# Attention: the product of probabilities and values as one plain fp32 matmul instead of three fp32r ones

**Trace summary.** The page is one execution under the profiler, slowest core; times in us unless marked ns, Lnnn a source line. Parts: engine busy times, 40 slices in busy tenths (PEclk is TensorE's granted clock), DMA queues, the critical chain, the costliest instruction groups (busy, mean ns, idle before and its releaser), DMA issues. The chain is left out here.

```text
span 931.8 us, 16551 instructions
## 1 busy us (share of the span) xinstructions
PE 827.5 (89%) x5183; PEld 710.9 (76%) x5183; DVE 748.7 (80%) x1584; ACT 534.5 (57%) x1079; POOL 352.4 (38%) x404
## 2 busy tenths in 40 slices
PE   4898999999668989998898999999985899999995
PEld 3776788888556867877776777777763699999995
DVE  5775888888888998898987988889877578888882
ACT  2113332222246877777676877767773177777772
POOL 2100222223344555455445455445300334444422
PEclk9898999999779999999999999999999599999998
DMA  6001011110100010000100100000006378798832
GB/s 215 1 1 34 18 51 51 51 51 1 45 1 1 24 46 1 1 18 8 46 1 2 40 0 0 1 1 1 1 2 224 119 223 229 184 265 223 226 75 23
DMA packets 24251, 58.36 MB, mean 63 GB/s; under 512 B 5160, under 2 KB 11696, under 8 KB 23664
## 3 DMA queue, kind: packets, MB, share of 16 engines
q1 hardware_dynamic: 18128, 48.56, 15.7%
q0 software_dynamic: 5760, 7.87, 5.5%
q10 hardware_dynamic: 288, 1.05, 0.4%
HBM read 51.43 MB, written 6.03 MB: 62 GB/s over the span
## 5 line engine op out<-in xcount | busy, mean ns | idle before, releaser
L1058 ACT ACTIVATE PT_hi<-bank 128x384 fp32r<-128x384 f32 (+1 forms) x128 | 70.2, 548 | 83.1 <-PE bank L1167 83.0
L1051 ACT ACTIVATE probs<-probs,exp_rtotal 128x384 f32<-128x384 f32 (+1 forms) x128 | 85.6, 669 | 27.7 <-DVE exp_rtotal L1343 25.8
L1325 DVE TENSOR_REDUCE negmax<-bank 128x1 f32<-128x384 f32 (+1 forms) x128 | 78.8, 615 | 26.5 <-PE bank L1158 23.2
L1044 ACT ACTIVATE probs<-bank,exp_bias,r 128x384 f32<-128x384 f32 (+1 forms) x128 | 92.1, 720 | 4.1 <-issue 2.3
L1336 DVE TENSOR_TENSOR PT_lo<-bank,PT_hi 128x384 fp32r<-128x384 f32 (+1 forms) x128 | 78.9, 616 | 16.3 <-ACT PT_hi L1058 13.7
L1609 POOL DMA_INDIRECT out_x<-d_y_rows,d_scatter_index x30 | 50.8, 1693 | 92.4 <-DVE d_y_rows L1824 87.9
L972 POOL TENSOR_TENSOR r<-means,c_minus_half 128x6 f32<-128x6 f32 x32 | 46.0, 1438 | 101.9 <-DVE means L1287 101.9
L1167 PE MATMUL bank<-ident,probs 128*128 128x128 f32 x448 | 72.6, 279 | 12.4 <-ACT probs L1051 12.1
L1805 DVE TENSOR_TENSOR d_w_lo<-d_w_raw,d_w_hi 128x1024 fp32r<-128x1024 f32 x60 | 73.4, 1226 | 7.4 <-ACT d_w_hi L1638 6.8
L963 POOL TENSOR_TENSOR squares<-q_rows 128x512 f32<-128x512 f32 x32 | 34.3, 1073 | 99.9 <-ACT kv_rows L1014 98.9
L88 PE MATMUL bank<-d_hT_of_slot_hi,d_w_lo 128*128 128x256 f32 x240 | 69.7, 290 | 2.7 <-DVE d_hT_of_slot_lo L1815 2.7
(11 more groups left out here) (270 smaller groups left out, 2883.2 us busy)
## 6 DMA issues: line engine op xcount, KB each, us to landing
d_w_raw<-in_wd SPq DMA_DIRECT2D x60, 512.0 KB, 4.7
b_w_raw<-in_wb SPq DMA_DIRECT2D x17, 384.0 KB, 3.0
c_w_raw<-in_wqkv SPq DMA_DIRECT2D x4, 1024.0 KB, 5.0
c_wo_raw<-in_wo SPq DMA_DIRECT2D x4, 512.0 KB, 3.9
ctxT_raw<-in_ctxT ACTq DMA_DIRECT2D x2, 512.0 KB, 6.9
x<-in_x SPq DMA_DIRECT2D x2, 512.0 KB, 7.0
h_rows<-h SPq DMA_DIRECT2D x2, 512.0 KB, 5.2
out_x<-x SPq DMA_DIRECT2D x1, 1024.0 KB, 7.9
```

Of the source, the lines that this page charges most:

```text
L1044: act.activation(probs[:, slot, 0:keys], banks[slot][:, 0:keys], ACT.Exp, bias=bias[:, slot:slot + 1], scale=r[:, b % 4, n % 2, n // 2:n / ...
L1051: act.activation(probs[:, slot, 0:keys], probs[:, slot, 0:keys], ACT.Copy, scale=rtotal[:, slot:slot + 1]).then_inc(s["probs_ready"], 1)
L1058: act.activation(PT[0][:, n // 4, 0:kt, n // 2 % 2, j * P:j * P + P], banks[2 + j][:, 0:kt * P].rearrange("p (k n) -> p k n", k=kt), ACT.C ...
L1325: v.tensor_reduce(negmax[:, slot:slot + 1], banks[slot][:, 0:keys], AX_X, ALU.max, negate=True).then_inc(s["negmax_done"], 1)
```

**Starting point.**

| what | before |
|---|---|
| time, median of 3 runs | 926.83 us (924.64 to 933.23) |
| the profiled execution: time / span | 933.9 us / 931.8 us |
| busy in the span: TensorE, VectorE, ScalarE, GpSimd | 827.5, 748.7, 534.5, 352.4 us |
| the 429 us from 275 to 704, which hold the attention's units: TensorE, VectorE, ScalarE, GpSimd busy | 389.37, 370.75, 314.40, 199.47 us |
| mean granted TensorE clock in that stretch | 0.97 of full |
| `V_lo` on VectorE, 300 to 690 us | 28 times, 10.5 us |

**Reference program.**

```python
k_full = jnp.concatenate([k_ctx, k], axis=1)
v_full = jnp.concatenate([v_ctx, v], axis=1)
k_full = jnp.repeat(k_full, rep, axis=2)
v_full = jnpp_repeat = jnp.repeat(v_full, rep, axis=2)
...
scores = jnp.einsum('blhd,bmhd->bhlm', q, k_full) * scale + mask
probs = jax.nn.softmax(scores, axis=-1)
out = jnp.einsum('bhlm,bmhd->blhd', probs, v_full)
out = out.reshape(B, L, NUM_HEADS * HEAD_DIM)
return out @ wo
```

**Patch.**

`V` and `PT` become single fp32 buffers. ScalarE copies V straight from the projection's PSUM bank to its place in `V`, before q and K; `kv_rows` keeps K alone and becomes `k_rows`. ScalarE's copy of the transposed probabilities writes `PT` whole. VectorE no longer writes `V_lo` and `PT_lo`. TensorE takes each of the value product's key tiles as one fp32 matmul (512 columns for three of them, 256 for the fourth) in place of three fp32r ones, and waits for the one copy.

```diff
-        V = pair("V", [P, 4, 2, 2, HD])
+        V = sb("V", [P, 4, 2, 2, HD], F32)
...
-        PT = pair("PT", [P, 2, 4, 2, S])
+        PT = sb("PT", [P, 2, 4, 2, S], F32)
...
-            def copy(g, j, two=banks[4:6]):
+            def copy(g, b, j, two=banks[4:6]):
...
-                at_least(act, s["v_lo"], n - 1)
+                at_least(act, s["pv_done"], (g - 3) * 2)
+                kv_of = two[1][:].rearrange("p (c m n) -> p c m n", c=2, m=2)
+                act.activation(V[:, b % 4, :, j, :], kv_of[:, :, 1, :], ACT.Copy).then_inc(s["v_copied"], 1)
                 act.activation(qs[:, j], two[0][:], ACT.Copy).then_inc(s["q_copied"], 1)
-                act.activation(ks[:, j], two[1][:], ACT.Copy).then_inc(s["copied"], 1)
-
-            def v_hi(g, b, j):
-                at_least(act, s["pv_done"], (g - 3) * 2)
-                act.wait_ge(s["copied"], g * 2 + j + 1)
-                vv = ks[:, j].rearrange("p (c n) -> p c n", c=2)[:, :, HD:2 * HD]
-                act.activation(V[0][:, b % 4, :, j, :], vv, ACT.Copy).then_inc(s["v_hi"], 1)
+                act.activation(ks[:, j].rearrange("p (c n) -> p c n", c=2), kv_of[:, :, 0, :],
+                               ACT.Copy).then_inc(s["copied"], 1)
...
-                act.activation(PT[0][:, n // 4, 0:kt, n // 2 % 2, j * P:j * P + P],
+                act.activation(PT[:, n // 4, 0:kt, n // 2 % 2, j * P:j * P + P],
                                banks[2 + j][:, 0:kt * P].rearrange("p (k n) -> p k n", k=kt),
-                               ACT.Copy).then_inc(s["pT_hi"], 1)
+                               ACT.Copy).then_inc(s["pT_ready"], 1)
...
                     at = slice(P if kt == 3 else 0, S)
-                    ins = product(pe, out[:, :, at], both(V, ALL, b % 4, kt // 2, kt % 2),
-                                  both(PT, ALL, half, kt, ALL, at), kt == 0, kt == 3, shared=True)
+                    ins = pe.matmul(out[:, :, at], V[:, b % 4, kt // 2, kt % 2], PT[:, half, kt, :, at],
+                                    start=kt == 0, stop=kt == 3, skip_group_check=True)
...
-            def v_lo(g, b, j):
-                v.wait_ge(s["v_hi"], g * 2 + j + 1)
-                vv = ks[:, j].rearrange("p (c n) -> p c n", c=2)[:, :, HD:2 * HD]
-                v.tensor_tensor(V[1][:, b % 4, :, j, :], vv, f32(V[0][:, b % 4, :, j, :]),
-                                ALU.subtract).then_inc(s["v_lo"], 1)
...
-            def pT_lo(g, n):
-                u, j, kt = g * UNITS + n, n % 2, keys_of(n % 2) // P
-                v.wait_ge(s["pT_hi"], u + 1)
-                at = (ALL, n // 4, slice(0, kt), n // 2 % 2, slice(j * P, j * P + P))
-                v.tensor_tensor(PT[1][at], banks[2 + j][:, 0:kt * P].rearrange("p (k n) -> p k n", k=kt),
-                                f32(PT[0][at]), ALU.subtract).then_inc(s["pT_lo"], 1)
...
             def step(g, b, n, kv):
-                if n and lies(g):
-                    pT_lo(g, n - 1)
-                if n == 0 and lies(g - 1):
-                    pT_lo(g - 1, UNITS - 1)
                 ahead(row_max, g, b, n + 2)
                 ahead(row_sum, g, b, n + 1)
```

More of the change, by code:

```diff
@@ L875, in attention @@
         qs = sb("q_rows", [P, 2, NQ], F32)
-        ks = sb("kv_rows", [P, 2, 4 * HD], F32)
+        ks = sb("k_rows", [P, 2, 2 * HD], F32)
         sq = sb("squares", [P, NQ + 2 * HD], F32)
@@ L907, in attention @@
             means_done r_ready roped rope_added qk_ready
-            qk_turned qkT_hi qkT_lo v_hi v_lo scores_ready negmax_done bias_ready exp_done rtotal_done
-            probs_ready p_turned pT_hi pT_lo pv_done oT_hi oT_lo out_half_done out_done out_added"""
+            qk_turned qkT_hi qkT_lo v_copied scores_ready negmax_done bias_ready exp_done rtotal_done
+            probs_ready p_turned pT_ready pv_done oT_hi oT_lo out_half_done out_done out_added"""
         s = {n: sem("c_" + n) for n in names.split()}
@@ L929, in rope @@
             for src, at, table, m in ((qs[:, j], slice(0, NQ), 0, REP),
-                                      (ks[:, j, 2 * HD:3 * HD], slice(NQ, NQ + HD), 1, 1)):
+                                      (ks[:, j, HD:2 * HD], slice(NQ, NQ + HD), 1, 1)):
                 a, o1, o2 = heads(src), heads(t1[:, at]), heads(t2[:, at])
@@ L963, in squares @@
                 p.tensor_tensor(sq[:, 0:NQ], qs[:, j], qs[:, j], ALU.mult).then_inc(s["squared"], 1)
-                kk = ks[:, j].rearrange("p (c n) -> p c n", c=2)[:, :, 0:HD]
-                p.tensor_tensor(sq[:, NQ:].rearrange("p (c n) -> p c n", c=2), kk, kk,
-                                ALU.mult).then_inc(s["squared"], 1)
+                p.tensor_tensor(sq[:, NQ:], ks[:, j], ks[:, j], ALU.mult).then_inc(s["squared"], 1)
             def inverse_root(g, b, j):
@@ L1052, in divide, with pT_copy @@
                                scale=rtotal[:, slot:slot + 1]).then_inc(s["probs_ready"], 1)
-            def pT_hi(g, n):
+            def pT_copy(g, n):
                 u, j, kt = g * UNITS + n, n % 2, keys_of(n % 2) // P
@@ L1057, in pT_hi @@
                 at_least(act, s["pv_done"], g * 2 + n // 4 - 1)
-                act.activation(PT[0][:, n // 4, 0:kt, n // 2 % 2, j * P:j * P + P],
+                act.activation(PT[:, n // 4, 0:kt, n // 2 % 2, j * P:j * P + P],
                                banks[2 + j][:, 0:kt * P].rearrange("p (k n) -> p k n", k=kt),
-                               ACT.Copy).then_inc(s["pT_hi"], 1)
-            copy(0, 0)
+                               ACT.Copy).then_inc(s["pT_ready"], 1)
+            copy(0, 0, 0)
             norm.scalar_hi(act, 1)
[L1064 to L1067, removed]
+            copy(0, 0, 1, first_banks[0, 1])
+            copy(1, 1, 0, first_banks[1, 0])
             qkT_hi(0, 0, 0)
             qkT_hi(0, 0, 1)
-            copy(1, 1, first_banks[1, 1])
+            copy(1, 1, 1, first_banks[1, 1])
             exp(0, 0, 0)
@@ L1085, in step @@
                         qkT_hi(g + 1, b + 1, 0)
-                        v_hi(g + 1, b + 1, 0)
-                        v_hi(g + 1, b + 1, 1)
                     if b == 1 and lies(g):
@@ L1090, in step @@
                 if n == 3 and lies(g + 2):
-                    copy(g + 2, 0)
+                    copy(g + 2, b + 2, 0)
                 if n == 4 and lies(g - 1):
@@ L1096, in step @@
                 if n == 7 and lies(g + 2):
-                    copy(g + 2, 1)
+                    copy(g + 2, b + 2, 1)
                     if b == 1 and lies(g + 3):
@@ L1100, in step @@
                 if lies(g):
-                    pT_hi(g, n)
+                    pT_copy(g, n)
                 ahead(divide, g, b, n + 1)
@@ L1163, in turn_p @@
                 pe.wait_ge(s["probs_ready"], u + 1)
-                at_least(pe, s["pT_hi"], u - 1)
-                at_least(pe, s["pT_lo"], u - 1)
+                at_least(pe, s["pT_ready"], u - 1)
                 for k in range(kt):
@@ L1172, in values @@
                 if 0 in key_tiles:
-                    pe.wait_ge(s["pT_hi"], g * UNITS + 4 * half + 4)
-                    pe.wait_ge(s["pT_lo"], g * UNITS + 4 * half + 4)
-                    pe.wait_ge(s["v_lo"], g * 2 + 2)
+                    pe.wait_ge(s["pT_ready"], g * UNITS + 4 * half + 4)
+                    pe.wait_ge(s["v_copied"], g * 2 + 2)
                     at_least(pe, s["oT_hi"], g * 2 + half)
@@ L1368, in _ @@
             norm.vector_lo(v, 1)
-            v_lo(0, 0, 0)
-            v_lo(0, 0, 1)
             add_rope(0, 0, 0)
@@ L1414, in step @@
                         add_out(g - 2, b - 2)
-                    if lies(g + 1):
-                        v_lo(g + 1, b + 1, 0)
-                        v_lo(g + 1, b + 1, 1)
                 if n == 6 and lies(g + 2):
```

**Estimate beforehand.** TensorE, busy for 389 of the attention's 429 us, was taken to bound the stage, with VectorE close behind at 371. 21 us more against 28 less made some 8 us faster: 919 us, range 902 to 938.

**After the run.** The kernel now needs 0.82% more time.

The changed kernel takes 936.77 us (median of 17 runs, 935.18 to 941.25) against 929.41 us for the kernel before, measured beside it (17 runs, 924.64 to 933.39). The ratio is 1.0082, with a 95% interval of 1.0063 to 1.0102: slower by 0.8%.

A forecast was written before the change was run, and what follows sets the result against it.

The forecast's parts named there:

- What the product costs: Attention's value product on TensorE: plain fp32 matmuls in place of three fp32r ones cost some 21 us more.
- The first fp32r matmul behind a transpose: Value product on TensorE: it starts its successor late, so a few of the 21 us come back.
- What the lighter VectorE gives back: Attention: without PT_lo (78.9 us) and V_lo (some 12 us) on VectorE, TensorE's waits shrink by 25 to 30 us.
- its queue no longer lags: VectorE in attention, at about 280 of 429 us: key and kT_lo waits almost go, softmax waits halve.
- The four waits it added up: TensorE's attention waits, about 38 us: scaled keys 17.1, kT_lo 2.7, softmax chain 18.1.
- the idea of the prediction: Attention: taking a quarter of VectorE's work away shortens TensorE's waits, by 25 to 30 us.
- The prediction's way to slower: Attention waits set by ScalarE and GpSimd stay, 21 us come on top: 947 us; slower by over 1% had 0.18.

The follow-up runs named there:

- the other block moved: Changed kernel with VectorE's rope-and-key-scaling block for the first tile put ahead of its step's row maximum: 938.79 us, ratio 1.0073 to the kernel before.

**Why the prediction was wrong.**

It forecast a gain of some 8 us, to 919 us in a range of 902 to 938. The kernel lost some 7 us: its 936.77 us lie inside the range, which was wide enough, but on the other side of the kernel before.

The main cause of the outcome: one plain fp32 matmul takes longer on TensorE, which sets the end, than the three fp32r matmuls it replaces, and VectorE's saved work was not what TensorE waited for. The changed kernel with its product taken again as three fp32r matmuls, still without any low halves, took 925.9 us, 0.6% under the kernel before, where the changed kernel is 0.8% above it.

- **What the product costs: right in kind, a third too large, and its price came out by luck.** The prediction put 21 us on TensorE, from 0.88 us for a 512-column fp32 matmul against 0.69 us for three fp32r ones. By the starts the four products of a half (four units) cost 0.47 to 0.50 us more, 15 to 16 us over all 128. The first fp32r matmul behind a transpose had made its successor late, which the prediction had named and not taken off. The 0.88 us came from a row of sixteen records of 256 columns in 7.19 us, read as 0.44 us for each matmul. The program issues eight matmuls there, since a plain fp32 matmul leaves two records (the value product's 128 left 256), so one took 0.90 us; and TensorE had half its clock in that stretch, 1.2 GHz (start:end, length, busy time, granted clock, DMA share, GB/s):

```profile
732.80:740.00 7.20, 7.20 (x18) 0.50 0.63 205
```

  At full clock that makes 0.45 us, as an estimate: the two misreadings cancel. The trace after has some 0.86 us for 512 columns (half of 1.72) against 0.23 for one fp32r matmul. The Trainium skill, in "FP8 and Floating Point Precision", section "TensorE Precision Notes", says that true FP32 takes four passes through the array; the trace agrees roughly, with a ratio of 3.7, if one fp32r matmul is taken for one pass, which no run here shows.
- **What the lighter VectorE gives back: the step that failed.** The prediction said that with VectorE at about 280 of 429 us "its queue no longer lags", and that 25 to 30 us of TensorE's waits would go. The four waits it added up went from 37.9 to 32.4 us: the one for kT_lo nearly went, as it had said (2.7 to 0.5), the softmax's went from 18.1 to 14.5 and not to half, and the largest, for the scaled keys, from 17.1 to 17.4. With PT_lo alone put back on VectorE the changed kernel took 940.36 us, ratio 1.0088 to the kernel before, not to be told from 1.0082 without it.
- **Why the waits stayed.** They come from a chain that begins and ends on TensorE and goes through a fixed place in VectorE's program. The timeline of all engines in the changed kernel, around one such wait:

```profile
505.37 0.23 PE L1149 MATMUL bank<-above_bf,ident_bf 128*128 128x128 bf16 x1
...
505.63 0.69 DVE L1308 TENSOR_REDUCE negmax<-bank 128x1 f32<-128x512 f32 x1 [2.75 <-PE bank L1149]
...
506.31 1.04 POOL L963 TENSOR_TENSOR squares<-q_rows 128x512 f32<-128x512 f32 x1 [3.59 <-ACT k_rows L1014]
506.36 1.01 DVE L1312 TENSOR_TENSOR exp_bias<-negmax,r 128x1 f32<-128x1 f32 x1
...
507.37 1.24 DVE L1279 TENSOR_TENSOR qk<-rope_cos,rope_sin 128x640 f32<-128x640 f32 x1
...
508.53 0.34 DVE L1280 SCALAR_TENSOR_TENSOR qk<-k_rows,r,headnorm 128x128 f32<-128x128 f32 x1
508.75 1.26 POOL L933 TENSOR_TENSOR rope_cos<-q_rows,cosw_q 128x512 f32<-128x512 f32 x1 [0.82 <-DVE qk L1279]
508.90 1.19 DVE L1284 TENSOR_SCALAR qk<-qk,r 128x128 f32<-128x128 f32 x1
...
510.23 0.65 PE L1135 MATMUL bank<-ident,qk 128*128 128x128 f32 x4 [1.25 <-DVE qk L1284]
```

  VectorE had nothing to do for 2.75 us. Then TensorE's scores arrived, the row maximum and its bias ran, and only behind them the three operations (L1279, L1280, L1284) that make the scaled keys, though their inputs had long been there. In the kernel before, VectorE stood idle for 1.09 us ahead of the same row maximum, so even there its work did not lag at this point:

```profile
505.82 0.69 DVE L1325 TENSOR_REDUCE negmax<-bank 128x1 f32<-128x512 f32 x1 [1.09 <-PE bank L1158]
```

  A lighter VectorE makes that idle time longer and moves no end.
- **The order was shown as the cause.** With these three operations put ahead of the row maximum and nothing else changed, the changed kernel took 912.3 us, ratio 0.9819 to the kernel before, and the wait of 17.4 us was gone. The same operations then end before the maximum begins. The timeline of VectorE in that kernel:

```profile
500.77 0.82 DVE L1279 TENSOR_TENSOR qk<-rope_cos,rope_sin 128x640 f32<-128x640 f32 x1
...
501.52 0.35 DVE L1280 SCALAR_TENSOR_TENSOR qk<-k_rows,r,headnorm 128x128 f32<-128x128 f32 x1
...
501.90 0.29 DVE L1284 TENSOR_SCALAR qk<-qk,r 128x128 f32<-128x128 f32 x1
...
502.26 0.69 DVE L1308 TENSOR_REDUCE negmax<-bank 128x1 f32<-128x512 f32 x1
```

- **Where the load does matter.** The kernel before with the same three operations moved took 921.26 us, ratio 0.9905; its wait for the divided probabilities, the end of the softmax, doubled from 12.1 to 24.5 us, where the changed kernel's stays at 11.6. So the idea of the prediction holds once VectorE's order no longer pins the wait: with the move in both kernels the change is about 0.9% faster, an estimate from the two ratios.
- **The other side.** The prediction's way to slower had the waits set by ScalarE's and GpSimd's part of the chains, at 947 us. The waits stayed for the most part, but the largest for VectorE's order, and the smaller price of the product, the earlier start (3 us) and some 5 us of smaller waits left it at 936.77.

What stays open: ScalarE's copy of V ahead of q and K was not run apart, and of the earlier start only 1.59 us (the V_lo operations in front of it) can be named. How the 5 us that three fp32r matmuls without low halves gained divide between the earlier start and VectorE was not measured apart either.

**What to carry to other kernels.**

Before counting a freed engine's time as a gain, look at the idle time of that engine just ahead of the work that ends each wait: where it was already idle there, its load is not the cause, and the place of the work in its program is. Count what three cheap matmuls cost by the distance of their starts, and compare that with the one that replaces them; fewer instructions are not less time. Before taking a price from a row, look up the granted clock there and count in the program how many matmuls its records are. A relief that measures as nothing can pay after another wait has been removed, so order first, then load.

**What the runs showed of the hardware.**

VectorE's scaling of the keys, 128x128 elements (L1284), took 0.29 us alone and 1.19 us when GpSimd's rope was running; the 1.26 us operation of GpSimd from 508.75 ends at 510.01, and VectorE's at 510.09. The bias, 128x1 elements, took 1.01 us beside GpSimd's squares and 0.16 us elsewhere. The block that makes the keys took 507.37 to 510.09, 2.72 us, in the changed kernel, and 500.77 to 502.19, 1.42 us, in the changed kernel with the block moved, where GpSimd had nothing to run until 503.18. The Trainium skill, in "SBUF — State Buffer", section "SBUF: two separate sides", says that GpSimd and VectorE share a pair of ports, which whichever starts first holds for its whole instruction; it concerns VectorE in a mode that uses both ports, or with two inputs in SBUF against a GpSimd operation that reads SBUF. The bias, with two inputs in SBUF, agrees with it: GpSimd's squares began first, at 506.31, and ended at 507.35, and the bias ended at 507.37. Which mode the scaling ran in no run here shows.

Behind some of the waits TensorE ran at a lower clock. Stretches around the wait above in the changed kernel (start:end, length, busy time of TensorE, its weight loads, VectorE, ScalarE and GpSimd, granted clock, DMA share, GB/s):

```profile
508.20:510.20 2.00, 0.55 (x3) 0.31 (x3) 1.97 (x4) 1.80 (x5) 1.45 (x2) 1.00 0.00 0
510.20:513.80 3.60, 3.57 (x17) 2.97 (x18) 2.18 (x7) 2.13 (x5) 2.17 (x5) 0.59 0.00 0
...
517.00:520.00 3.00, 3.00 (x20) 2.51 (x19) 0.63 (x2) 1.68 (x4) 0.50 (x1) 1.00 0.00 0
```

Behind the 2 us in which TensorE worked for 0.55, the granted clock fell: over the next 3.60 us, with TensorE busy for 3.57, its mean was 0.59 of 2.4 GHz, so mostly 1.2 GHz, and from 517 to 520 us it was 1.00 again. That did not follow every wait: from 537 to 539 us TensorE worked for 0.55 of 2 us as well, and the granted clock stayed at 1.00 there and in the next 2 us. The granted clock over the stage, in the kernel before (275 to 704 us) 0.97, was 1.00 in the changed kernel with the keys made early:

```profile
270.00:695.00 425.00, 401.19 (x2311) 298.97 (x2310) 297.35 (x702) 308.93 (x703) 200.50 (x271) 1.00 0.06 18
```

In the changed kernel it was 0.98 from 275 to 712 us. Two hundredths of 437 us are some 9 us by this estimate from the profiled executions; the medians of the granted clock over all runs of the two kernels, 0.957 and 0.961 of full, would make some 4 us of 937. With the wait of 17.4 us that is 21 to 26, and the move brought 24 (a ratio of 0.9819 against 1.0082 without it). That the clock rose because this wait went is not shown: with the other block moved, which left the wait at 17.4 us, the changed kernel had 0.99.
